# A DRAM scratch laid out by pair, place and tile instead of by tile, pair and partition

## What was changed

The two scratch tensors become one, ordered by pair, place (a pair has four), tile, and then 32 positions of 192 channels. A pair is written by two transfers, one for each tile, in runs of 768 bytes, instead of two transfers of 512-byte and 256-byte runs. A chunk is read by two transfers, one for `cols` in runs of 512 bytes and one for `cols_rest` in runs of 256 bytes, instead of four in which each partition was one run of 16 KB or 8 KB. The bytes, and where they end up on chip, are the same.

```diff
--- before.py
+++ after.py
@@ -103,8 +103,7 @@
 def lowpass_kernel(nc, xt, w1t, b1, w2t, b2, filter_w, filter_h, filter_corner, out):
 
 
-    rows = nc.dram_tensor("rows", (2, ALL_PAIRS, P, P), F32, kind="Internal").ap()
-    rows_rest = nc.dram_tensor("rows_rest", (2, ALL_PAIRS, P, DR), F32, kind="Internal").ap()
+    rows = nc.dram_tensor("rows", (ALL_PAIRS, 2 * WTOP, 2, WW, D), F32, kind="Internal").ap()
 
     ctx = ExitStack()
     with ctx:
@@ -254,10 +253,10 @@
                     sp.wait_ge(s_ylo, y_parts_before(GROUPS * i))
                     sp.wait_ge(s_yrest, 2 * GROUPS * i)
                 places = 2 * WTOP
-                for t in range(2):
-                    for part, source in ((cols, rows), (cols_rest, rows_rest)):
-                        sp.dma_start(part[2 * places * CHUNKS[c][0] + t:2 * places * CHUNKS[c][1]:2, :, :].rearrange("p w d -> p (w d)"),
-                                     source[t, first:end, :, :].rearrange("q (n w) d -> (q n) (w d)", w=WW)).then_inc(s_cols[c], 16)
+                own = slice(2 * places * CHUNKS[c][0], 2 * places * CHUNKS[c][1])
+                of_pairs = rows[first:end, :, :, :, :].rearrange("q n t w d -> (q n t) w d")
+                for part, channels in ((cols[own], slice(0, P)), (cols_rest[own].rearrange("p w (v d) -> p (w v) d", v=2), slice(P, D))):
+                    sp.dma_start(part, of_pairs[:, :, channels]).then_inc(s_cols[c], 16)
 
             for n in range(2):
                 k = slice(HALF * n, HALF * (n + 1))
@@ -363,7 +362,7 @@
 
                 if n == 0:
                     for chunk in s_cols:
-                        pe.wait_ge(chunk, 4 * 16 * (i + 1))
+                        pe.wait_ge(chunk, 2 * 16 * (i + 1))
                 if n >= O_BANKS:
                     pe.wait_ge(s_yev, Y_BANKS * i + n - O_BANKS + 1)
                 elif i >= 1:
@@ -465,8 +464,8 @@
 
             def write_rows(a):
                 act.wait_ge(s_fs, a + 1)
-                for part, channels in ((rows, slice(0, P)), (rows_rest, slice(P, D))):
-                    act.dma_start(part[:, a, :, :].rearrange("t p d -> p t d"), filt[:, a % FILT_SLOTS, :, channels]).then_inc(s_fw[a % FILT_SLOTS], 16)
+                for t in range(2):
+                    act.dma_start(rows[a, :, t, :, :], filt[:, a % FILT_SLOTS, t, :]).then_inc(s_fw[a % FILT_SLOTS], 16)
 
             def make_absolute(i, n):
                 act.wait_ge(s_yev, Y_BANKS * i + n + 1)
```

## The computation

```python
def fft_low(x):
    xb = jnp.transpose(x, (0, 3, 2, 1))
    w, h = (xb.shape[-2], xb.shape[-1])
    mask = _low_mask(w, h)            # the middle 32 x 32 frequencies
    fft = jnp.fft.fftshift(jnp.fft.fft2(xb, norm='forward'), axes=(-2, -1))
    fft = fft * mask
    inv = jnp.fft.ifft2(jnp.fft.ifftshift(fft, axes=(-2, -1)), norm='forward').real
    inv = jnp.abs(inv)
    return jnp.transpose(inv, (0, 3, 2, 1))
xs = jnp.einsum('bhwc,dc->bhwd', x, W1) + b1
xs = jax.nn.gelu(xs, approximate=False)
xs = fft_low(xs)
xs = jnp.einsum('bhwd,cd->bhwc', xs, W2) + b2
return x + xs
```

## Baseline

| | |
|---|---|
| time, median of 2 runs | 307.14 us (300.95 and 313.33) |
| the profiled execution's own time | 300.22 us |
| its span, slowest core (the eight: 286.4 to 298.4) | 298.4 us |
| TensorE, VectorE, ScalarE busy | 92%, 78%, 45% |
| share of the chain of work: TensorE, DMA | 58%, 22% |
| bytes moved on this core, mean rate | 64.86 MB, 217 GB/s |
| SyncE issues one store of output, 512 runs of 1.5 KB | 0.53 us |
| SyncE issues one read of the scratch (median) | 0.58 us |
| issue to landing, median: `rows<-filt`, `rows_rest<-filt` | 4.9 us, 7.2 us |
| issue to landing, median: `cols<-rows`, `cols_rest<-rows_rest` | 9.0 us, 9.0 us |

### Profiler output for the unedited kernel

One profiled execution on the slowest core, in us unless ns is written; L12 is line 12 of the kernel. 1 busy time (PEld: TensorE's weight loads), 2 busy tenths in 40 slices (PEclk: granted clock), 3 DMA queues, 4 the chain that ended last, 5 costly groups with the idle time before them and its releaser, 6 DMA issues.

```text
span 298.4 us, 4432 instructions; the slowest of 8 cores (286.4 to 298.4 us)
## 1 busy us (share of the span) xinstructions
PE 275.2 (92%) x1562; PEld 247.5 (83%) x1562; DVE 231.5 (78%) x409; ACT 133.7 (45%) x250; POOL 56.2 (19%) x74
## 2 busy tenths in 40 slices
PE   6879999999984999999999999986959999999994
PEld 5779999999973987888989898985839988888883
DVE  2689999999882588889988889953545888878873
ACT  4467667787553483132736376733004822111100
POOL 0014335777323000000302023424000000000000
PEclk9999999999999899999999999995998999999999
DMA  7999989998965002798999997968445056666667
GB/s 164 312 335 293 270 271 212 352 260 227 269 151 126 2 0 76 257 279 248 348 300 285 334 306 204 234 146 185 108 151 192 0 182 232 223 229 236 232 230 235
DMA packets 43814, 64.86 MB, mean 217 GB/s; under 512 B 11280, under 2 KB 38544, under 8 KB 43280
## 3 DMA queue, kind: packets, MB, share of 16 engines
q1 hardware_dynamic: 26384, 58.29, 63.8%
q10 hardware_dynamic: 17408, 6.30, 9.0%
HBM read 33.12 MB, written 31.46 MB: 216 GB/s over the span
## 4 chain that ended last, share of the span: by engine, by line
PE 58%; DMA 22%; DVE 7%; ACT 4%; SPq 3%; issue 3%; ACTq 1%; POOL 1%; DVEq 0%
DMA rows_rest<-filt 13%; PE ps_h L335 9%; PE ps_o L374 8%; PE ps_o L392 7%; PE ps_o L400 7%; PE ps_o L401 7%; PE ps_o L393 7%; PE ps_o L408 7%; DMA x<-xt_dram 6%; PE ps_h L336 4%; DMA cols_rest<-rows_rest 3%; DVE xlo L571 3%; SPq L259 2%; ACT xhi L450 2%; DVE hid_lo L592 1%
## 5 line engine op out<-in xcount | busy, mean ns | idle before, releaser
L335 PE MATMUL ps_h<-w1s,xhi 128*128 128x384 f32 x384 | 111.5, 358 | 3.3 <-DVE xlo L645 2.1
L336 PE MATMUL ps_h<-w1s,xlo 128*128 128x192 f32 x384 | 96.1, 250 | 0.0
L637 DVE SCALAR_TENSOR_TENSOR x<-ps_o,b_cols,x 128x512 f32<-128x512 f32 x96 | 69.2, 747 | 19.8 <-PE ps_o L408 19.7
L335 PEld LDWEIGHTS ps_h<-w1s,xhi 128*128 128x128 f32 x384 | 72.1, 188 | 4.9 <-DVE xlo L571 1.8
L336 PEld LDWEIGHTS ps_h<-w1s,xlo 128*128 128x128 f32 x384 | 73.2, 191 | 0.1
L571 DVE TENSOR_TENSOR xlo<-x,xhi 128x768 fp32r<-128x768 f32 (+1 forms) x65 | 63.5, 979 | 5.5 <-ACT xhi L450 5.5
L450 ACT ACTIVATE xhi<-x 128x768 fp32r<-128x768 f32 (+1 forms) x65 | 52.4, 815 | 23.1 <-DMA x<-xt_dram 12.9
L699 POOL TENSOR_TENSOR diff<-hid 128x192 f32<-128x192 f32 x30 | 22.1, 738 | 126.5 <-ACT hid L458 126.5
L392 PE MATMUL ps_o<-y_rest,w_hi 128*128 128x512 f32 x96 | 38.8, 405 | 0.3 <-DVE x L637 0.3
L400 PE MATMUL ps_o<-y_hi,w_hi 128*128 128x512 f32 x96 | 38.6, 402 | 0.0
L401 PE MATMUL ps_o<-y_hi,w_lo 128*128 128x512 f32 x96 | 38.5, 401 | 0.0
(11 more groups left out here) (46 smaller groups left out, 271.8 us busy)
## 6 DMA issues: line engine op xcount, KB each, us to landing
x<-xt_dram SPq DMA_DIRECT2D x30, 768.0 KB, 8.2
out_dram<-x SPq DMA_DIRECT2D x30, 768.0 KB, 5.0
rows<-filt ACTq DMA_DIRECT2D x32, 128.0 KB, 4.9
cols<-rows SPq DMA_DIRECT2D x12, 256.0 KB, 9.0
rows_rest<-filt ACTq DMA_DIRECT2D x32, 64.0 KB, 7.2
cols_rest<-rows_rest SPq DMA_DIRECT2D x12, 128.0 KB, 9.0
out_dram<-x SPq DMA_DIRECT2D x6, 256.0 KB, 3.0
x<-xt_dram SPq DMA_DIRECT2D x3, 384.0 KB, 7.2
```

What stands on the lines that cost most here:

```text
L335: nc.tensor.matmul(h[:, 0:2 * D], hi, w1s[:, k, :], start=k == 0, stop=False)
L336: ins = nc.tensor.matmul(h[:, D:2 * D], lo, w1s[:, k, 0:D], start=False, stop=k == KC - 1)
L637: nc.vector.scalar_tensor_tensor(x_unit, ps_o[u % O_BANKS][:].rearrange("p (t n) -> p t n", t=GTILES), b2_cols[:, k:k + 1], x_unit, ALU.ad ...
```

## On the chip

Run time went up by 7.6%.

The changed kernel took 319.87 us (median of 11 runs, 317.97 to 327.64), the kernel before 299.35 us in the same comparison. The ratio is 1.076, 95% interval 1.071 to 1.081: slower by 7.6%, about 22 us. The slowest core's span went from 298.4 to 319.4 us. The ratio leaves out executions that ran slow in a part of the chip, the medians do not, and the profiled executions of the kernel before and of experiment 4 were such slow ones, so a difference of a microsecond or two on a single core is not read here as an effect.

A forecast was written before the change was run, and what follows sets the result against it. TensorE, 92% busy where the change acts, bounds the kernel; its three stalls, about 11.7 us, cap the gain. From 300.2 us, less 8.8 and plus 3 leaves about 294.5; predicted 295 us, 288 to 304 in 8 of 10 cases.

The forecast's parts named there:

- Half the write packets: Scratch writes: 17408 packets become 8192 of 768 bytes, so the second image's last write, 6.25 us, loses about 2 us.
- The stall behind the write of 16.44 us: That write's wait held ScalarE, the split, then TensorE; short read packets should mostly remove the stall: 3 us.
- Two read issues per chunk instead of four: Scratch reads: fewer issues of about 0.65 us save 2.6 us in the first image, 1.2 us in the second.
- an output store of 512 runs: Sign for the read issues: such a store issues in 0.53 us, so more runs should not cost more to issue.
- Short reads cost 3 us: Scratch reads: 16384 packets at 25 to 50 ns, 26 to 51 us per engine against about 29; charged 3 us.
- The named danger: Short DRAM reads well over 50 ns delay x loads and the last read: about 308 us; slower by over 2%: 0.14.

The follow-up runs named there:

- experiment 4: Against the kernel before: 768-byte writes in order tile, pair, position, with an unused row after every 32 only for pairs 0 to 11 of each image; 312.85 us, ratio 1.045.

## Afterwards

### Why the prediction was wrong

The forecast was 295 us, between 288 and 304. Its terms add up (300.2 less 8.8 and plus 3 us is 294.4), but they left out what cost most.

**The main cause.** The new order of the scratch makes the DRAM side of a write 4 blocks of 32 rows, where it was 128 rows, and each of the 64 writes then runs on 4 DMA engines instead of 16: the write queue has 256 packets of 4 bytes instead of 1024, and at most 7 of its packets overlap in time instead of 25. An order with the same 768-byte write runs and the same 512-byte and 256-byte read runs, whose writes stay on 16 engines, took 299.22 us (ratio 1.006). One unused row after every 32, which gives the DRAM side of a write that shape and leaves the runs as they are, took it to 318.33 us (1.070). The change as made took 319.87 us (1.076). Thus 6.4 of the 7.6% are the spread of the writes over engines.

**Half the write packets, so that the last write of the second image lands about 2 us sooner.** This is the step that failed. It added the packets up over all 16 engines and took for granted that they are spread as before. The profile before held the hint: 17408 packets are 16384 runs and 1024 more, 16 for each of 64 writes. The packets did fall from 17408 to 8448, but the last write of the second image took 7.94 us instead of 6.25 us, and in the mean of the eight cores 7.7 us instead of 2.9 us. The queue's share of all 16 engines even fell, from 9.0% to 6.1%. But on the engines that carry it, it rose, by an estimate from the packet times: 8192 packets at 37.5 ns are 307 us, 77 us on each of 4 engines; before, 8192 at 19.6 ns and 8192 at 31.6 ns were 419 us, 26 us on each of 16. Nor was the gain there on 16 engines. With 768-byte runs the last writes landed after 4.0 and 2.2 us in the mean, with short reads and the old write runs after 3.7 and 2.1 us. The 6.25 us from which 2 us were to be saved were one core's. Another had 1.8 us.

**The stall behind the write of 16.44 us goes, 3 us.** The direction was right, the size was not reached. With short reads alone ScalarE's wait for a free slot of `filt` fell from 4.1 to 2.2 us in the mean of the eight cores, and TensorE's wait for the split of hidden values (a VectorE step between the GELU and the filter along W) from 4.1 to 2.4 us. With whole rows on 16 engines as well they were 0.2 and 2.0 us. In the changed kernel a larger stall took its place: ScalarE stood at the issue of its own writes, on the slowest core 18.6 us in nine waits of up to 5.5 us, so that the GELU and all behind it came late, and the wait for the split was 8.1 us in the mean.

**Two read issues per chunk instead of four save 3.8 us.** The forecast was 2.6 us in the first image and 1.2 us in the second. For the last two chunks of the first image eight issues took 5.2 us before, and the four of after 5.1 us (0.88, 0.77, 2.21 and 1.28 us). In the second image the reads of the last chunk were indeed issued within 0.7 us instead of 1.9 us, but the last of them landed 7.95 us after its issue instead of 4.06 us. Earlier in that image two issues took 6.02 and 3.36 us. The step took from an output store of 512 runs that more runs do not make an issue longer. With short reads alone the median issue was 0.65 and 0.76 us instead of 0.58 us, and with the writes on 4 engines the longest grew: 5.9 us with the unused rows, 2.8 us without them.

**Short reads cost 3 us.** With the reads alone cut into 512-byte and 256-byte runs, still four to a chunk, the kernel took 301.2 us against 297.84 us, 3.4 us more (ratio 1.012, 1.006 to 1.017). That is the size forecast, but partly by luck: the 3.4 us already contain what the shorter stall gave back, and TensorE's wait for the last reads alone grew by 4.5 us in the mean. The named danger, 308 us by slow short reads, was the wrong one. The loss was larger and came from the writes.

**Where the time went.** In the mean of the eight cores the profiled span grew by 22.1 us: 13.4 us before the first filter along H, 7.4 us before the second, 1.3 us behind it. TensorE's wait for the last reads accounts for 14.1 us of it, the wait for the split of hidden values for 4.0 us, and 3.6 us are TensorE taking longer for the same instructions, at a lower mean granted clock (on the slowest cores 0.957 instead of 0.976). On these cores TensorE was idle for 22.9 us in the first stretch instead of 11.1 us, and then took 4.1 us longer there for the same work at a clock of 0.95 instead of 1.00. Put on four engines alone, the writes of the first twelve pairs of each image cost 3.9% over the layout that keeps 16, those of the last four pairs 1.7%. Both lengthen the wait for the last reads, from 9.7 to 14.1 and 14.3 us in the mean. The early pairs alone also bring back ScalarE's issue waits (on the slowest cores 11.2 us against 0.2 us), and with them the wait for the split (in the mean 6.3 us against 2.0 us). Why they make the last reads late as well, and how much the x loads lose to the loaded engines, was not separated. Nor was the last 0.6% between 1.070 and 1.076, whose intervals overlap. The two kernels differ in the order of the scratch and in two reads per chunk instead of four, and the last reads landed after 10.01 and 7.95 us in the changed kernel, 7.47 and 6.01 us in the one with unused rows. Two reads per chunk were never tried alone.

### What to carry to other kernels

For each DMA, look at the outermost dimension of both sides before counting packets or bytes: a DRAM layout that breaks 128 even rows into 4 blocks with gaps moved this write from 16 engines to 4. The total DMA share hides this; the small packets left over after the data packets of a queue, divided by its transfers (1024/64 and 256/64 here), show how many engines a transfer uses. One core's time for one transfer is a poor base for a forecast: the last write took 1.8 to 6.3 us over the eight cores of one execution. A layout that keeps the rows of a transfer evenly spaced, here tile, pair, position, kept the same run lengths at 0.6% over the old time.

### What the runs showed of the hardware that had not been expected

- An engine that issues DMAs can be held for microseconds with no semaphore to wait for. The same ScalarE write of 128 x 768 bytes was issued in 0.40 us in the median, at most 1.56 us, on 16 engines, and in 0.54 us, at most 3.99 us, on 4 (5.58 us in the changed kernel). SyncE's reads were held too, up to 6.02 us, where 1.14 us was the longest before.
- The shape of a transfer's DRAM side changed the number of engines with bytes and runs held: an unused row of 768 bytes after every 32 took it from 16 to 4, and the time up by 19 us. Runs of 768 bytes in place of 512 and 256 left it at 16.
- Reads in runs of 512 and 256 bytes cost more packet time, but little of the kernel's. In the packet records of the kernel with short reads (slowest core) the 256-byte packets of the scratch reads took 28.9 ns in the mean and the 512-byte ones 42.9 ns, where before runs of 8 and 16 KB took 543 and 1131 ns. Hence 32 short ones (925 and 1373 ns) cost about 70% and 20% more than one long one, and the kernel took 1.2% longer.
